# Twelve short GpSimd sums in place of three long ones, and the rows of one group normalised by ScalarE

**Profiler page.** The page is one execution under the profiler, slowest core; times in us unless marked ns, Lnnn a source line. Parts: engine busy times, 40 slices in busy tenths (PEclk is TensorE's granted clock), DMA queues, the critical chain, the costliest instruction groups (busy, mean ns, idle before and its releaser), DMA issues. The chain is left out here.

```text
span 1588.3 us, 23521 instructions
## 1 busy us (share of the span) xinstructions
PE 1467.3 (92%) x8615; PEld 1209.0 (76%) x8615; DVE 1142.2 (72%) x2255; ACT 687.8 (43%) x1288; POOL 553.1 (35%) x571
## 2 busy tenths in 40 slices
PE   8878669999995799999998999999998999989997
PEld 6445558999994566666647888888887989979996
DVE  6577685774104878888647868787867888999995
ACT  1135124555553322222223333333347767767774
POOL 2423055555653122222310210000006545547666
PEclk7888579999997999999999999999999999999998
DMA  6547829999973311111115011111222000000001
GB/s 212 219 145 237 271 82 260 278 290 276 290 188 91 106 67 66 67 67 67 67 53 175 20 45 54 53 54 54 67 66 74 28 14 14 1 1 27 28 14 40
DMA packets 125618, 167.87 MB, mean 106 GB/s; under 512 B 13840, under 2 KB 89656, under 8 KB 124480
## 3 DMA queue, kind: packets, MB, share of 16 engines
q1 hardware_dynamic: 111712, 144.89, 27.5%
q0 software_dynamic: 9216, 12.59, 4.4%
q10 hardware_dynamic: 4576, 8.90, 1.7%
HBM read 124.36 MB, written 41.99 MB: 105 GB/s over the span
## 5 line engine op out<-in xcount | busy, mean ns | idle before, releaser
L2561 POOL TENSOR_TENSOR ff_hid_lo<-ff_hid,ff_hid_hi 128x512 fp32r<-128x512 f32 x128 | 169.8, 1329 | 164.5 <-ACT ff_hid_hi L2476 163.1
L1353 PE MATMUL h_ps<-xT,w 128*128 128x128 f32 x1536 | 203.2, 286 | 1.1 <-ACT xT L1005 1.1
L1353 PEld LDWEIGHTS h_ps<-xT,w 128*128 128x128 f32 x1536 | 190.2, 198 | 9.5 <-issue 9.5
L2813 PE MATMUL ff_down<-ff_w_hi,ff_hid_hi 128*128 128x256 f32 x512 | 147.3, 288 | 8.2 <-POOL ff_hid_lo L2561 4.5
L2814 PE MATMUL ff_down<-ff_w_lo,ff_hid_hi 128*128 128x256 f32 x512 | 145.8, 285 | 0.0
L2815 PE MATMUL ff_down<-ff_w_hi,ff_hid_lo 128*128 128x256 f32 x512 | 145.8, 285 | 0.0
L1467 PE MATMUL k_ring<-w_hi,hT_hi 128*128 128x512 f32 x256 | 118.9, 464 | 9.8 <-DVE hT_lo L1689 3.7
L1903 PE MATMUL k_acc<-wide_rows,hk 128*128 128x512 f32 x256 | 119.4, 599 | 2.5 <-ACT wide_rows L1839 2.5
L1201 DVE TENSOR_TENSOR yT<-yT_ps,b2T 128x256 f32<-128x256 f32 x48 | 20.4, 424 | 133.2 <-PE yT_ps L1367 129.0
L2260 PE MATMUL q_out_ps<-kv_sums,wide_rows 128*128 128x256 f32 x512 | 115.5, 379 | 0.0
L1830 ACT ACTIVATE k_squares<-k_ring 128x1024 f32<-128x1024 f32 x32 | 32.8, 1025 | 180.9 <-PE k_ring L1469 180.9
(11 more groups left out here) (469 smaller groups left out, 3499.0 us busy)
## 6 DMA issues: line engine op xcount, KB each, us to landing
w<-in_L_ffn_W_dram SPq DMA_DIRECT2D x48, 1024.0 KB, 6.0
w<-in_L_ffn_W_dram SPq DMA_DIRECT2D x48, 256.0 KB, 8.1
expert_sum_dram<-f_zero SPq DMA_DIRECT2D x8, 1024.0 KB, 15.3
x<-in_L_attn_x_dram SPq DMA_DIRECT2D x4, 1024.0 KB, 12.4
h_dram<-hg SPq DMA_DIRECT2D x8, 512.0 KB, 3.9
h_dram<-hk SPq DMA_DIRECT2D x8, 512.0 KB, 6.0
hT_dram<-hT_hi SPq DMA_DIRECT2D x8, 512.0 KB, 6.7
hT_dram<-hT_lo SPq DMA_DIRECT2D x8, 512.0 KB, 7.4
```

Of the source, the lines that this page charges most:

```text
L1353: last = pe.matmul(h_ps[:, e % 2, s * KD + c, :], w1[:, ring_slot(e % RING), s, k, c::KD], xT[:, e % 2, k, :], start=(k == 0), stop=(k == ...
L2561: pool.tensor_tensor(hid_lo[:, m % PARTS, :], hid[:, m % WHOLES, :], hid_hi[:, m % PARTS, :].bitcast(F32), ALU.subtract).then_inc(part_low, 1)
L2813: pe.matmul(into, hid_hi[:, m % PARTS, tile], high[:, c, :], start=(c == 0 and j % 2 == 0), stop=False)
```

**Starting point.**

| what | value |
|---|---|
| median of 3 runs | 1584.24 us (1584.24 to 1586.03) |
| the profiled execution's own time, its span | 1589.98 us, 1588.3 us |
| busy share: TensorE, VectorE, ScalarE, GpSimd | 92%, 72%, 43%, 35% |
| 495 to 527 us: TensorE, VectorE, ScalarE, GpSimd busy | 18.47, 23.18, 4.62, 9.74 us of 32 |
| 527 to 540 us: the same | 9.52, 11.99, 2.92, 1.03 us of 13 |
| granted TensorE clock, 495 to 527, 527 to 540, 540 to 556, 556 to 700 us | 0.75, 1.00, 0.89, 1.00 |
| TensorE's wait for the second group's low parts (L1689), ended at 542.31 us | 3.69 us |

**Reference program.**

```
h = _layernorm(x) * (1 + cb) + sb
x = x + gb * ffn0(h)                 # experts: two partial sums in DRAM, added here
h = _layernorm(x) * (1 + ca) + sa    # layer 1
k = einsum('bnd,dhk->bnhk', h, Wk)   # h = 16 heads of 64
data_dash = einsum('bnhd,md->bnhm', k * dn, proj)
diag = sum(square(k)) * dn * dn / 2
kf = ratio * (exp(data_dash - diag - max(data_dash)) + eps)
kv = einsum('bnhm,bnhd->bhmd', kf, v)
```

**Change tried.** GpSimd's three operations on the second group (add the two parts, multiply by the gate, add to x; four tiles each) become twelve of one tile each: four adds, four multiplications, four adds, each step of a tile waiting for the step before it on that tile. VectorE no longer normalises this group's rows in four operations; it computes a bias, minus mean times reciprocal deviation, in one operation on 128x4 (`shift_second`), between the reduction of the third tile's squares and its row peak. ScalarE then computes x * rstd + bias for the four tiles (`normalise_second`), after the third tile's squares and the fourth's transpose. VectorE waits for that and modulates the rows in two operations as before.

```diff
+        second_shift = t.sb("k_second_shift", [P, G])
...
-                    pool.tensor_tensor(h, h, landing(n), ALU.add).then_inc(summed, 1)
-                    pool.wait_ge(summed, 1)
-                    pool.tensor_tensor(h, h, mod[:, 0:1, GB, :].to_broadcast([P, G, D]), ALU.mult).then_inc(summed, 1)
-                    pool.wait_ge(summed, 2)
-                    pool.tensor_tensor(x, x, h, ALU.add).then_inc(summed, 1)
+                    for j in range(G):
+                        pool.tensor_tensor(h[:, j, :], h[:, j, :], landing(n)[:, j, :], ALU.add).then_inc(summed, 1)
+                    for j in range(G):
+                        pool.wait_ge(summed, j + 1)
+                        pool.tensor_tensor(h[:, j, :], h[:, j, :], mod[:, 0, GB, :], ALU.mult).then_inc(summed, 1)
+                    for j in range(G):
+                        pool.wait_ge(summed, G + j + 1)
+                        pool.tensor_tensor(x[:, j, :], x[:, j, :], h[:, j, :], ALU.add).then_inc(summed, 1)
...
+                def shift_second():
+                    dve.wait_ge(rstd_ready, 1)
+                    dve.scalar_tensor_tensor(second_shift[:], mv[:, :, 0], -1.0, rstd[:], ALU.mult, ALU.mult).then_inc(second_shifted, 1)
+
                 def rows(n):
-                    dve.wait_ge(rstd_ready, n)
                     h = hk[:, n % KV_RING]
-                    for j in range(G):
-                        v.mark(dve.tensor_scalar(h[:, j, :], g.x[:, n * G + j, :], mv[:, j, 0:1], rstd[:, j:j + 1], ALU.subtract, ALU.mult))
-                    v.sync()
+                    if n == 1:
+                        dve.wait_ge(second_normed, 1)
+                    else:
+                        dve.wait_ge(rstd_ready, n)
+                        for j in range(G):
+                            v.mark(dve.tensor_scalar(h[:, j, :], g.x[:, n * G + j, :], mv[:, j, 0:1], rstd[:, j:j + 1], ALU.subtract, ALU.mult))
+                        v.sync()
...
                             diag(i)
+                            if i == 2:
+                                shift_second()
                             shift(i)
...
-                                dve.wait_ge(summed, 3)
+                                dve.wait_ge(summed, 3 * G)
                                 statistics(1)
...
+                def normalise_second():
+                    act.wait_ge(second_shifted, 1)
+                    for j in range(G):
+                        last = act.activation(hk[:, 1, j, :], g.x[:, G + j, :], ACT.Identity, scale=rstd[:, j:j + 1], bias=second_shift[:, j:j + 1])
+                    last.then_inc(second_normed, 1)
...
+                        if n < 0 and j == 2:
+                            normalise_second()
```

More of the change, by code:

```diff
@@ L1520, in performer_keys @@
                                                                          mk.sem("k_tile_turned"), mk.sem("k_tile_high"), mk.sem("k_tile_low"))
-        summed = mk.sem("k_group_summed")
+        summed, second_shifted, second_normed = mk.sem("k_group_summed"), mk.sem("k_second_shifted"), mk.sem("k_second_normed")
         first_in, second_in = [mk.sem(f"sum0_in{i}") for i in range(KV_RING)], [mk.sem(f"sum1_in{i}") for i in range(2)]
```

**Estimate beforehand.** VectorE was taken to bound the key stage's opening (515 to 542 us), with TensorE waiting for it. Gains of 2.1 us (shorter GpSimd waits) and 1.2 us (normalisation), about 3.3 us, gave 1580.9 us, range 1577.5 to 1583.5.

**After the run.** About level: a run takes 0.2% less time than it did.

The changed kernel took 1582.4 us (median of 22 runs, 1579.01 to 1588.59) against 1585.55 us for the kernel before, run beside it 22 times (1582.3 to 1591.24). The ratio is 0.998, 95% interval 0.997 to 0.9989: 3.15 us less, between 1.7 and 4.8 us.

What follows compares the result with a forecast made beforehand.

Steps and rivals of the forecast that it cites:

- The freed 2.9 us, of which TensorE takes 2.1: Key stage's opening: shorter GpSimd operations free about 2.9 us of VectorE's waits; TensorE can take only some 2.1 us.
- VectorE's remaining wait behind GpSimd: Last tile's rows: VectorE waits for at most one short GpSimd operation of about 0.65 us, say 0.4 us each time.
- The 1.2 us of the normalisation that should reach the end: Opening: ScalarE takes four normalisations, 1.37 us of VectorE; the bias operation gives back 0.2 us; 1.2 us counted.
- the whole gain of the opening: TensorE is busy for all of 144 us from 556 to 700 us, so time gained earlier should reach the end whole.
- the two likely outcomes of the forecast: Whole kernel: faster by over 0.2% (below 1581.1 us), chance 0.51; within 0.2%, chance 0.43.
- The way to the other side: Opening: GpSimd keeps the memory port, VectorE ends 1.5 us later, ScalarE's table load delays rows; about 1586 us; slower: 0.06.
- the forecast 1.5 to 2.5: Opening: GpSimd's sums end about 1.5 to 2.5 us later, near 524.5, still ahead of the statistics needing them.

**Why the prediction was right in its time and in its main cause, and where a step missed.**

**The main cause.** The kernel is faster because VectorE no longer waits for whole long GpSimd operations while it prepares the first group's last tile. Its two operations with two SBUF inputs took 2.24 and 2.47 us beside GpSimd operations of 2.4 us, 1.16 and 1.40 beside operations of half that size, 0.89 and 0.85 beside quarters, and 0.48 undisturbed. With GpSimd's sums split alone the kernel took 1582.31 us against 1585.77 beside it, ratio 0.9978 (0.9964 to 0.9992), and the opening's narrow length (from those two operations to the second group's first key matmul) fell by 2.25 us of 24.42. With the normalisation moved to ScalarE alone it took 1586.09 us, ratio 0.9998 (0.9981 to 1.0016), and the narrow length fell by 1.42 us. The whole change took 1582.4 us, ratio 0.998 (0.997 to 0.9989), which is no shorter than the split alone: the times do not show that the normalisation shortens the execution; it is seen only in the narrow length.

The Trainium skill's page "SBUF — State Buffer", section "Who interferes with whom", states that a VectorE instruction with two SBUF inputs contends with a GpSimd instruction that reads SBUF; the page's section "SBUF: two separate sides" adds that whichever starts first holds the shared ports for its whole instruction and the other is fully blocked. The trace agrees: with GpSimd operations whole, halved and quartered, each of the two VectorE operations ended 0.28 us behind the end of one GpSimd operation, whatever that one's length. The Trainium skill's page "SBUF — State Buffer", section "Who interferes with whom", also says that a VectorE instruction with at most one SBUF input doesn't contend, outside the two-port modes. Here too the trace agrees: in the changed kernel the subtraction that reads PSUM and one SBUF tile took 1.21 us amid GpSimd's operations (at 512.73) and 1.22 us without them (at 526.22).

**The freed 2.9 us, of which TensorE takes 2.1: borne out.** The forecast put VectorE's remaining wait behind GpSimd at 0.4 us for each of its two operations; it was 0.41 and 0.37 us, which frees 4.71 - 1.74 = 2.97 us. TensorE's wait of 1.90 us, for the last tile's rows, vanished, and its projection of the tile before became the limit. The forecast read that this projection ends just ahead of 521 us; by the trace its last matmul ends at 521.13, where the 1.90 us wait begins. With the split alone 2.25 us were gained: VectorE's next wait, for the fourth tile's transpose, grew from 1.10 to 1.83 us and took 0.73 of the 2.97 us.

**The 1.2 us of the normalisation that should reach the end: sized well alone, mis-sized in the sum.** The forecast took VectorE's 1.37 us of normalisations less 0.2 us for the new bias operation. Alone the move brought 1.42 us, and the ScalarE operations took 2.07 us (forecast 1.6), which hid behind VectorE's work. The bias operation cost nothing that can be seen: the row peak of the third tile starts 1.31 us behind the start of the squares' reduction with it (523.76 to 525.07), 1.32 without (529.99 to 531.31). But in the changed kernel the narrow length fell by 2.48, 2.49 and 2.47 us in three profiles, not by 3.67, the sum of the parts. The missing 1.2 us is VectorE's new wait of 1.24 to 1.25 us for the fourth tile's feature matmuls, eight or nine of which ran up to 0.43 us apart rather than 0.23. The forecast had taken them, without saying so, at the speed they had before. With TensorE's 2.04 us wait ahead of them filled by eight unused matmuls, all twelve ran 0.23 us apart and the gain was 3.63 us.

The granted clock of those matmuls was 0.62 over the stretch, against 1.00 before; 512 columns in 0.427 us is the level of 1.2 GHz. The Trainium skill's page "TensorE: Matmul & The Clock Gate" gives a start-to-start distance of 426.7 ns for 512 columns on the cold array, section "Wait — 56ns, not 53.3ns?"; the trace agrees (529.40 to 529.82 to 530.25).

**How much of it reaches the end.** The forecast let the whole gain of the opening reach the end. Over a wider length, from VectorE's first tile sum to ScalarE's squares of the second group's third tile, where the clock is full again in every trace, the changed kernel gained 2.37, 3.89 and 2.38 us in three profiles, 2.9 on average, against the one profile of the kernel before. The time fell by 3.15 us (ratio 0.998, interval of the gain 1.7 to 4.8 us), where 3.3 were forecast. That the two agree so closely is partly luck: the sum was too low in its parts (3.67 measured) and too high in ignoring the clock. The 3.15 us are also 0.199% of 1585.55 us, on the very border between the two likely outcomes of the forecast, over 0.2% faster (0.51) and within 0.2% (0.43).

**The way to the other side did not occur.** The forecast's way to a slower kernel was that GpSimd keeps the memory port from one short operation to the next, and that ScalarE has to load a table. But VectorE got its turn after one short operation: its two operations took 0.89 and 0.85 us. GpSimd's sums take 1.36 us longer (8.74 against 7.38 us), just under the forecast 1.5 to 2.5, and end ahead of the statistics that need them (519.70 against 521.83). The trace has no table load on ScalarE in that stretch.

**What stays open.** Why the clock falls ahead of or within the fourth tile's matmuls is not settled. It did in three of three profiles of the changed kernel, behind a wait of 2.04 us; it did not in the one profile with that wait filled, nor in the one with GpSimd's sums in halves, where the waits were 0.44 and 1.41 us, nor in the kernel before and the one with the normalisation alone (0.44 and 1.38 us each), which fits the wait as the cause. But an earlier wait of 1.90 us in the kernel before, ahead of the third tile's keys, was followed by matmuls at full level, and with the sums split alone the very same wait of 2.04 us stood ahead of the matmuls and they ran at full level, in one profile. In that one the clock had risen early in the stage, 3.1 us after the first key matmul instead of 4.9 to 6.1 us in the others; whether this goes with it was not tried.

**What to carry to other kernels.**

Where an operation of VectorE reads two SBUF tiles on the critical path while GpSimd works, look whether its duration in the trace ends just behind a GpSimd operation: its wait is set by that operation's length, so cut GpSimd's work into pieces until the wait no longer ends last, and no further (halves were enough here: with them 3.57 us of the narrow length were gained, with quarters 3.63 at best). When two gains on one chain are added up, recheck what runs beside the chain at its new pace: here 1.2 of 3.7 us went because most of TensorE's next twelve matmuls ran at the lower clock level (0.43 us apart, not 0.23) in every profile of the changed kernel. A change of 1 to 3 us in 1585 us is seen more easily in the length of a stage than in the times: the narrow length of the changed kernel agreed within 0.02 us in three profiles, while its 22 times lay between 1579 and 1589 us.

**What the runs showed of the hardware that was not expected.**

GpSimd pays for the turns too: the four short multiplications during which VectorE took its two turns lasted 3.19 us, the four adds on either side 2.82 and 2.81 us; a multiplication right behind VectorE's turn took 0.92 us rather than 0.73. Cutting a GpSimd operation of 128x1024 into four made it last 2.82 instead of 2.40 us, 0.14 us for each further piece.

The same code with the same waits does not always get the same clock: in the three profiles of the changed kernel the slow matmuls began at the fifth, at the first and at the fifth of the twelve, and in one of the three the second group's first matmuls were spared. That alone moves the wide length by 1.5 us.
